# The last sequence of a Mamba and mixture-of-experts kernel: its out-projection in banks of its own, the expert lists merged at other places, the residual loaded ahead of the stores, the shared expert behind the indices

## The chip, the cores and the metric

One core of a Trainium2 chip runs the whole program. The metric is the device time of one execution in microseconds (us). Engines are named as in the profile: PE (TensorE matmuls), PEld (its weight loads), DVE (VectorE), ACT (ScalarE), POOL (GpSimd), SP (SyncE, which issues most DMAs).

## What is computed

Eight sequences of 512 tokens with 256 features pass one layer. The attention half is a Mamba-style scan; the second half is a mixture of 64 experts of which each token takes six.

```python
x = x + mamba(layernorm(x))          # in-proj, conv, scan in tiles of 128 tokens, gate, out-proj
h = layernorm(x)
scores = sigmoid(h @ gate_w)         # router, 64 experts in 8 groups: best 4 groups, then best 6 experts
y = sum over the 6 chosen experts of weight * (silu(h @ w_gate[e]) * (h @ w_up[e])) @ w_down[e]
    # each expert keeps only its first CAP = 48 tokens over all sequences, in token order
shared = (silu(h @ ws_gate) * (h @ ws_up)) @ ws_down
x = x + y + shared
```

## The kernel before, in words

Work comes in iterations `it` from -1 to 8 (`NSEQ` = 8). Iteration `it` runs stage A (layer norm, in-projection, convolution) of sequence `it + 1`, stage B (the scan, four tiles `j` of 128 tokens) of sequence `it`, and stage C (out-projection, second layer norm, router, shared expert) of sequence `it - 1`. The order inside an iteration is written out by hand for each engine, so each engine meets its instructions in program order and semaphores (`wait_ge`) hold it until another engine is done. Iteration 7 has stages B and C, iteration 8 has only stage C of the last sequence, number 7. Below, "sequence 7" is this last one.

On PE, `SLOTS` gives the order of the projections of stages A and C, and they take the two PSUM banks `bR0` and `bR1` in turn (`BANK`), so that each waits for the reader of the one before it in its bank. For stage C the slots are `ssq` (sum of squares of the gated scan output, for its RMS scale), `sel` (the one-hot choices of the sequence before, transposed), `out0` and `out1` (out-projection of two tiles each), `router`, `gate`, `up`, `down0`, `down1` (shared expert). The transposes `LN2a` and `LN2b` of the normalised rows `xr` go to bank `bTR`. The other banks belong to the scan (`bXT`, `bSEG`, `bSM`, `bCS`, `bY`).

On DVE, stage C is `mean_square` (reads `ssq`; POOL raises it to the power -0.5, `root`), `residual` (x1 = scale * out-projection + residual row), `ln2_in` (statistics; POOL again takes a root), `ln2_out` (writes `xr`), `route_groups`, `shared`, `choose_groups`, `shared_out`, `choose_experts`, `expert_weights_of`.

The capacity of 48 needs, for each expert, its first 48 tokens over all sequences. `choose` writes a key for each chosen token into `keys`, `take` draws the 48 largest keys of a pair of sequences with six rounds of MAX8 and MATCH_REPLACE8 (`ROUNDS` = 6). At the end `gather_lists` joins the lists of sequences 0 to 5 with the keys of sequence 6 into `cat` (a part of tile `sz`), `merge` draws 48 out of these 800 columns in six rounds that stand between the steps of iteration 8, and behind it `choose` and six rounds over 48 + 512 columns of `keys` add sequence 7. Their result becomes the indices `idxT`. Only then can the routed experts begin: POOL gathers token rows by index, PE runs 32 pairs of experts (`turn_tokens`, `gate_up`, `turn_hidden`, `down`, `combine`; four `token_rows` steps before and between the first ones), and POOL adds the results to the output by 24 indirect DMAs (`scatter`), each of which waits for the one before.

On SP, iteration `it` issues `load_residual` (`xres`), the loads of stage A, and `store_c` (rows `xr`, then outputs `yo`, of sequence `it - 1`); iterations 7 and 8 also load expert weights into tiles that the scan has given up. `ln2_out` waits until the rows of the sequence before are stored.

## Time and profile before

| what | value |
|---|---|
| median of 3 runs | 768.55 us (768.3 to 769.61) |
| profiled execution, its own time | 772.37 us |
| its span in the profile | 770.6 us |
| PE busy | 618.2 us (80%) |
| DVE busy | 523.6 us (68%) |
| ACT busy | 292.5 us (38%) |
| POOL busy | 266.0 us (35%) |
| mean granted clock of PE | 0.898 |

The profiled execution took 1.8 us outside its span and was 3.8 us slower than the median. Busy shares are averages over stages. In the trace iteration 7 runs from about 512 to 566 us, iteration 8 (the last sequence alone) to 607 us, the indices are made by 618 us, and the routed experts fill the rest. The granted clock is given as a share of 2.4 GHz: 0.50 is the lower level, 1.2 GHz, and 1.00 the upper.

### The profile page before, as it was taken

The page shows a single profiled execution, that of the slowest core. Times are in us where ns is not written, and L with a number is a line of the kernel's source. Part 1 is how long each engine was busy: PE and PEld are TensorE (multiplying, and loading weights), DVE is VectorE, ACT ScalarE, POOL GpSimd, SP SyncE. Part 2 cuts the span into 40 slices and gives each one's busy share as a digit, 9 for nine tenths or more (in the row PEclk, how much of TensorE's full clock was granted, in tenths as well). Part 3 has the DMA queues.
Part 4 walks back from the last instruction along what each step waited for, and adds up shares of the span by engine and source line. Part 5 has one row for each costly group of instructions (what it writes and reads, how often), then busy time and mean ns, then how long its engine had stood idle before and what let it go on. Part 6 is the DMA issues. An engine that isn't in the chain of part 4 may idle for free.

```text
span 770.6 us, 11322 instructions
## 1 busy us (share of the span) xinstructions
PE 618.2 (80%) x3217; PEld 413.6 (54%) x3217; DVE 523.6 (68%) x1588; ACT 292.5 (38%) x704; POOL 266.0 (35%) x278
## 2 busy tenths in 40 slices
PE   3758798989988989998889899897865189767860
PEld 2326466657655655764566576565653176444530
DVE  1635748886897888689788868977687936434510
ACT  3344444454553345455334545423201025333420
POOL 3132433342523334143233425233212053456632
PEclk9988998899998989999998999998896669989975
DMA  9000200102102010210201020044052139865422
GB/s 297 12 1 1 62 1 1 36 1 90 35 0 91 0 34 0 89 34 0 89 0 34 0 89 7 0 127 116 1 173 69 62 86 269 225 178 109 71 28 28
DMA packets 37360, 49.09 MB, mean 64 GB/s; under 512 B 4064, under 2 KB 32448, under 8 KB 37184
## 3 DMA queue, kind: packets, MB, share of 16 engines
q1 hardware_dynamic: 32320, 40.17, 16.9%
q0 software_dynamic: 4992, 8.39, 6.2%
q8 instruction: 16, 0.26, 0.1%
q14 instruction: 32, 0.26, 0.1%
HBM read 34.63 MB, written 12.88 MB: 62 GB/s over the span
## 4 chain that ended last, share of the span: by engine, by line
DVE 34%; PE 31%; issue 14%; DMA 12%; ACT 5%; POOL 1%; DVEq 1%; POOLq 0%; ACTq 0%; SPq 0%
DMA out_y<-cth,sidxi 11%; PE bR L595 9%; DVE acc L1312 6%; PE bR L610 4%; PE bY L551 2%; DVE acc L1315 2%; DVE dtv L1291 2%; PE bY L552 2%; PE bSEG L505 2%; DVE first L1520 2%; DVE keys L1523 1%; DVE sc L1413 1%; DVE xr L1261 1%; PE bCS L538 1%; PE bY L554 1%
## 5 line engine op out<-in xcount | busy, mean ns | idle before, releaser
L595 PE MATMUL bR<-front 128*128 128x512 f32 x288 | 155.6, 678 | 27.8 <-DVE acc L1315 26.0
L595 PEld LDWEIGHTS bR<-front 128*128 128x128 f32 x288 | 56.5, 211 | 88.7 <-issue 50.5
L1125 POOL TENSOR_TENSOR xc<-cth,acc 128x512 f32<-128x512 f32 x40 | 51.0, 1275 | 143.7 <-ACT cth L851 143.1
L1312 DVE SCALAR_TENSOR_TENSOR acc<-bR,cw,acc 128x511 f32<-128x511 f32 x80 | 59.8, 747 | 22.7 <-ACT acc L844 19.7
L1132 POOL TENSOR_TENSOR sq<-sq 128x256 f32<-128x256 f32 x32 | 23.3, 727 | 122.2 <-ACT sq L918 122.2
L610 PE MATMUL bR<-wout,g 128*128 128x256 f32 x256 | 63.2, 409 | 2.6 <-DVE ms L1380 2.6
L1221 POOL DMA_INDIRECT out_y<-cth,sidxi x24 | 38.3, 1596 | 63.5 <-ACT cth L1038 29.0
L610 PEld LDWEIGHTS bR<-wout,g 128*128 128x128 f32 x256 | 52.3, 207 | 11.6 <-DVE ms L1380 3.4
L551 PE MATMUL bY<-xc,dskip_diag 128*128 128x128 f32 x256 | 54.4, 296 | 0.9 <-ACT csT L894 0.9
L552 PE MATMUL bY<-Wt,xd 128*128 128x128 f32 x256 | 51.4, 284 | 0.0
L1116 POOL TENSOR_TENSOR Wt<-Ex,cbm 128x512 f32<-128x512 f32 x32 | 42.3, 1321 | 19.8 <-issue 17.2
L1209 POOL DMA_INDIRECT g<-rows,idxT x32 | 31.3, 978 | 47.4 <-issue 42.7
L551 PEld LDWEIGHTS bY<-xc,dskip_diag 128*128 128x128 f32 x256 | 41.3, 201 | 9.1 <-issue 9.1
L844 ACT ACTIVATE acc<-bR,cb,cw 128x512 f32<-128x512 f32 x40 | 31.1, 777 | 31.7 <-PE bR L595 31.1
L552 PEld LDWEIGHTS bY<-Wt,xd 128*128 128x128 f32 x256 | 41.0, 201 | 0.0
L918 ACT ACTIVATE sq<-bY 128x512 f32<-128x512 f32 x32 | 19.0, 593 | 52.8 <-PE bY L554 42.4
L554 PE MATMUL bY<-csT,S 128*128 128x128 f32 x192 | 37.9, 280 | 0.0
L859 ACT ACTIVATE front<-bR 128x512 f32<-128x512 f32 x32 | 19.1, 597 | 46.8 <-PE bR L595 46.7
L1371 DVE TENSOR_TENSOR g<-bY,sz 128x512 f32<-128x512 f32 x32 | 22.1, 690 | 21.4 <-ACT sq L918 20.7
L908 ACT ACTIVATE xd<-bXT,dth 128x128 f32<-128x128 f32 x128 | 36.5, 378 | 0.0
L849 ACT ACTIVATE cth<-acc 128x512 f32<-128x512 f32 x40 | 25.0, 625 | 29.5 <-DVE acc L1315 29.1
L1345 DVE SCALAR_TENSOR_TENSOR cs<-sm,ec 128x256 f32<-128x256 f32 x24 | 32.5, 1353 | 2.8 <-ACT ec L884 2.8
(232 smaller groups left out, 1341.5 us busy)
## 6 DMA issues: line engine op xcount, KB each, us to landing
rows<-xr SPq DMA_DIRECT2D x8, 640.0 KB, 3.3
front<-in_x SPq DMA_DIRECT2D x8, 512.0 KB, 3.7
xres<-in_x SPq DMA_DIRECT2D x8, 512.0 KB, 6.0
out_y<-yo SPq DMA_DIRECT2D x8, 512.0 KB, 4.9
wgu<-in_w_gate SPq DMA_DIRECT2D x12, 192.0 KB, 4.2
wgu<-in_w_up SPq DMA_DIRECT2D x12, 192.0 KB, 4.4
wdr<-in_w_down SPq DMA_DIRECT2D x12, 192.0 KB, 5.4
front<-in_w_gate SPq DMA_DIRECT2D x10, 192.0 KB, 4.4
```

Source lines behind the costliest of these rows:

```text
L551: mm(bY[:, h * P:(h + 1) * P], dskip_diag[:, h], xc[:, par, h, tile], start=True, stop=False)
L552: last = mm(bY[:, h * P:(h + 1) * P], xd[:, b, h], Wt[:, b, h], start=False, stop=(j == 0))
L554: last = mm(bY[:, h * P:(h + 1) * P], S[:, b, a], csT[:, b, h], start=False, stop=True)
L595: last = mm(dst[:], win[:, k, m * P:(m + 1) * P], xnT[:, k, :], start=(k == 0), stop=(k == KD - 1))
L610: last = mm(dst[:, half * D:(half + 1) * D], g[:, par, h, j * P:(j + 1) * P], wout[:, h], start=(h == 0), stop=(h == H - 1))
L908: last = fn(xd[:, j % 2, h], bXT[:, h * HD:(h + 1) * HD], ACT.Copy, scale=dth[:, par, j * H + h:j * H + h + 1])
L1116: tt(Wt[:, b], Ex[:, b], cbm[:, b].rearrange("p (o q) -> p o q", o=1).to_broadcast([P, H, P]), ALU.mult).then_inc(w_ready, 1)
L1125: tt(xc[:, par, c], cth[:, n % 2], acc[:, n % 2], ALU.mult).then_inc(xc_ready, 1)
L1209: nc.gpsimd.indirect_dma_start(out=xg[:, n], out_offset=None, in_=rows[:, :], in_offset=bass.IndirectOffsetOnAxis(ap=idxT[:, i:i + 1], axis=0)
L1221: nc.gpsimd.indirect_dma_start(out=out[:, :], out_offset=bass.IndirectOffsetOnAxis(ap=sidxi[:, t:t + 1], axis=0), in_=oc[:, t % 4], in_off ...
L1312: stt(a[:, k:L], src[:, 0:L - k], cw[:, c, 3 - k:4 - k], a[:, k:L], ALU.mult, ALU.add).then_inc(conv_step, 1)
L1345: stt(cs[:, b], sm[:, b, N:2 * N].rearrange("p (o n) -> p o n", o=1).to_broadcast([P, H, N]), 0.25, ec[:, b, 0:H].rearrange("p (h o) -> p ...
```

## The change

Four things, all at the end of the program.

- The out-projection, `ssq` and the choices of sequence 7 leave `bR0` and `bR1`: tiles 0 and 1 go to `bXT`, tiles 2 and 3 to `bSEG`, `ssq` to `bSM` between them (`last_out`), the choices to `bTR`.
- `cat` holds only the lists of sequences 0 to 5, 288 columns. `gather_lists` and four rounds over it stand in iteration 7, the other two in iteration 8. Sequence 6 is added in `merge_seven` by six rounds over 560 columns of `keys` and four small instructions on 48 columns. `last_sequence` gives the DVE order of iteration 8.
- SP loads the residual rows of sequence 7 in iteration 7, before the stores of sequence 6.
- `shared` and `shared_out` of sequence 7 move behind the indices, and so do `down0` and `down1` on PE.

```diff
-        cat = part(2 * (2 * PAIRS * CAP + L), "sz", E)...
+        cat = part(2 * (2 * PAIRS * CAP), "sz", E)...
+        six = ktok[0:E]
...
-                if hasC:
+                if hasC and not (isinstance(it, int) and it == NSEQ):
                     load_residual(it - 1)
...
                 if isinstance(it, int) and it == NSEQ - 1:
                     for i in range(KEPT, KEPT + FRONT_HOMES):
                         expert_weights(i)
-                if isinstance(it, int) and it == NSEQ:
+                    load_residual(NSEQ - 1)
+                if hasC:
+                    store_c(it - 1)
+                if isinstance(it, int) and it == NSEQ - 1:
                     for i in range(KEPT + FRONT_HOMES, WRING):
                         expert_weights(i)
-                if hasC:
-                    store_c(it - 1)
...
+            def last_out(par):
+                s = NSEQ - 1
+                pe.wait_ge(xd_ready, at(s, TILES, TILES - 1))
+                pe.wait_ge(g_ready, at(s, TILES, 1))
+                out_tile(bXT, par, 0)
+                out_tile(bXT, par, 1).then_inc(early_ready, 1)
+                pe.wait_ge(ex_ready, at(s, TILES, TILES - 1))
+                pe.wait_ge(g_ready, at(s, TILES, 2))
+                out_tile(bSEG, par, 2)
+                pe.wait_ge(ss_ready, at(s, TILES, TILES - 1))
+                pe.wait_ge(cb_ready, at(s, TILES, TILES - 1))
+                for j in range(TILES):
+                    last = mm(bSM[:, j:j + 1], ss[:, par, j * P:(j + 1) * P], ones[:, 0:1], start=True, stop=True)
+                last.then_inc(projC_ready, 1)
+                pe.wait_ge(g_ready, at(s, TILES, 3))
+                out_tile(bSEG, par, 3).then_inc(projC_ready, 2)
...
             def turn_hidden(i):
                 pe.wait_ge(ehs_ready, i + 1)
-                if i >= 2:
+                if i < 2:
+                    pe.wait_ge(yo_ready, 1 + at(NSEQ - 1, 2, 1))
+                else:
                     pe.wait_ge(ht_copied, i - 1)
...
             token_rows(0)
+            for name in ("down0", "down1"):
+                slot_wait(pe, name, NSEQ - 1, False, True, (False, True))
+                finish(NSEQ - 1, 1, name)
             token_rows(1)
...
+            def merge_seven(rounds):
+                if 0 in rounds:
+                    wait_read(dve, "sel", NSEQ - 2)
+                    merge_link(cp(keys[0:E, 0, 0:CAP], six))
+                first_of(keys[0:E], kfirst[0:E], rounds)
+                if ROUNDS - 1 not in rounds:
+                    return
+                merge_link(ts(six, kfirst[0:E], float(L), float(L), ALU.is_le, ALU.mult))
+                merge_link(stt(six, kfirst[0:E], 0.0, six, ALU.is_gt, ALU.mult))
+                merge_link(tt(kfirst[0:E], kfirst[0:E], six, ALU.add))
+                merge_link(cp(keys[E:P, 0, 0:CAP], kfirst[0:E]))
...
+            def last_sequence(c, ch):
+                choose_experts(c - 1, held[0])
+                mean_square(c)
+                expert_weights_of(c - 1, held[0])
+                held[0].done()
+                residual(c, 0)
+                residual(c, 1)
+                ln2_in(c)
+                choose(c - 1, 0, bR[BANK["sel"]])
+                merge_six(range(4, 5))
+                ln2_out(c)
+                merge_six(range(5, ROUNDS))
+                merge_seven(range(4))
+                route_groups(c, ch)
+                choose_groups(c, ch)
+                choose_experts(c, ch)
+                expert_weights_of(c, ch)
+                merge_seven(range(4, ROUNDS))
...
                     read_small(it, 2)
                     decays(it, 2)
-                if isinstance(it, int) and it == NSEQ:
-                    merge(range(3, 5))
+                if last:
+                    gather_lists()
                 if hasC:
                     route_groups(c, ch)
+                if last:
+                    merge_six(range(2))
...
                     decays(it, 3)
+                if last:
+                    merge_six(range(2, 4))
                 if hasC:
                     shared(c, ch)
...
             cp(idxT[:], tokT[:]).then_inc(idx_ready, 1)
+            shared(NSEQ - 1, chains[0])
+            chains[0].done()
...
                     same_token(i // LOT * PER_LOT + i % LOT)
+                if i == 0:
+                    shared_out(NSEQ - 1)
                 weight_of(i)
```

PE, from the last shared-expert matmul of sequence 6 to the first transposes of `xr` of sequence 7; before:

```order
L626 MATMUL bR0<-wsd,hs 128x256
L604 MATMUL bR0<-ones,ss 128x1 [waits ss_ready,yo_ready]
L604 MATMUL bR0<-ones,ss 128x1 x3
L635 MATMUL bR1<-ident,sel 64x128 [waits yo_ready,sel_ready]
L635 MATMUL bR1<-ident,sel 64x128 x3
L610 MATMUL bR0<-wout,g 128x256 [waits g_ready,ssq_read]
L610 MATMUL bR0<-wout,g 128x256 x7
L610 MATMUL bR1<-wout,g 128x256 [waits g_ready,keys_ready]
L610 MATMUL bR1<-wout,g 128x256 x7
L576 MATMUL bTR<-ident,xr 128x128 [waits trC_copied,x2_ready]
```

The same place after the change:

```order
L632 MATMUL bR0<-wsd,hs 128x256
L604 MATMUL bXT<-wout,g 128x256 [waits g_ready,xd_ready]
L604 MATMUL bXT<-wout,g 128x256 x7
L604 MATMUL bSEG<-wout,g 128x256 [waits g_ready,ex_ready]
L604 MATMUL bSEG<-wout,g 128x256 x3
L657 MATMUL bSM<-ones,ss 128x1 [waits cb_ready,ss_ready]
L657 MATMUL bSM<-ones,ss 128x1 x3
L604 MATMUL bSEG<-wout,g 128x256 [waits g_ready]
L604 MATMUL bSEG<-wout,g 128x256 x3
L641 MATMUL bR1<-ident,sel 64x128 [waits yo_ready,sel_ready]
L579 MATMUL bTR<-ident,xr 128x128 [waits trC_copied,x2_ready]
```

The out-projection (`wout,g`) no longer waits for DVE's reading of `ssq` and `keys`; `ssq` and the choices now stand behind three and four of its tiles. Each row of a matmul here is two records in the profile.

DVE, from the end of `choose_experts` of sequence 6 to the statistics of sequence 7; before (the row `kfirst<-sz` is one round of `merge`):

```order
L1476 SCALAR_TENSOR_TENSOR xr<-tmp,wrec 128x4x64 [waits c_step]
L1380 TENSOR_SCALAR ms<-bR0 128x4 [waits projC_ready]
L1506 TENSOR_TENSOR keys<-bR1,rank_rev 64x512 [waits selt_ready]
L1548 MEMSET sz 64x1 x6
...
L1540 MAX kfirst<-sz 64x8 [waits merge_step]
L1542 MATCH_REPLACE sz<-kfirst,sz 64x800 [waits merge_step]
L1392 SCALAR_TENSOR_TENSOR x1<-bR0,rms,xres 128x256 [waits yo_ready,xres_loaded,projC_ready,rms_root,merge_step]
L1392 SCALAR_TENSOR_TENSOR x1<-bR0,rms,xres 128x256
L1540 MAX kfirst<-sz 64x8
L1542 MATCH_REPLACE sz<-kfirst,sz 64x800 [waits merge_step]
L1392 SCALAR_TENSOR_TENSOR x1<-bR1,rms,xres 128x256 [waits projC_ready,merge_step]
```

After:

```order
L1416 TENSOR_SCALAR ms<-bSM 128x4 [waits projC_ready]
L1518 TENSOR_REDUCE wsum<-tmp 128x4 [waits sel_ready]
L1519 RECIPROCAL wrec<-wsum 128x4 [waits c_step]
L1520 SCALAR_TENSOR_TENSOR xr<-tmp,wrec 128x4x64 [waits c_step]
L1436 SCALAR_TENSOR_TENSOR x1<-bXT,rms,xres 128x256 [waits yo_ready,early_ready,xres_loaded,rms_root]
L1436 SCALAR_TENSOR_TENSOR x1<-bXT,rms,xres 128x256
L1436 SCALAR_TENSOR_TENSOR x1<-bSEG,rms,xres 128x256 [waits projC_ready]
...
L1550 TENSOR_TENSOR keys<-bR1,rank_rev 64x512 [waits selt_ready]
L1584 MAX ktok<-sz 64x8
L1586 MATCH_REPLACE sz<-ktok,sz 64x288 [waits merge_step]
L1296 TENSOR_SCALAR xr<-x1,mvc,nwc 128x256 [waits ln2_root,rows_stored,merge_step]
```

No list work stands ahead of the residual sums any more; `ms` moved ahead of the expert weights of sequence 6, and the keys of sequence 6 behind the statistics.

PE, from the indices to the first expert; before:

```order
L721 MATMUL bY<-tokT,sq 128x8 x5
L751 MATMUL bSM<-ident,tokP 128x128 [waits packed_ready]
L751 MATMUL bSM<-ident,tokP 128x128 x3
L751 MATMUL bCS<-ident,tokP 128x128 [waits packed_ready]
L751 MATMUL bCS<-ident,tokP 128x128 x3
```

After:

```order
L751 MATMUL bY<-tokT,sq 128x8 x5
L781 MATMUL bSM<-ident,tokP 128x128 [waits packed_ready]
L781 MATMUL bSM<-ident,tokP 128x128 x3
L632 MATMUL bR1<-wsd,hs 128x256 [waits hs_ready]
L632 MATMUL bR1<-wsd,hs 128x256
L632 MATMUL bR0<-wsd,hs 128x256 [waits hs_ready,gate_read]
L632 MATMUL bR0<-wsd,hs 128x256
L781 MATMUL bCS<-ident,tokP 128x128 [waits packed_ready]
L781 MATMUL bCS<-ident,tokP 128x128 x3
```

The four matmuls of `down0` and `down1` of sequence 7 now stand between the first and the second `token_rows`.

## Rows read from the trace of the kernel before

**Rows 1.** The chain that ended last (start us, us, what), 560 to 642 us.

```profile
567.85 12.80 issue
...
641.53 6.54 DMA out_y<-cth,sidxi
```

**Rows 2.** Instructions of DVE in order of time, 566 to 582 us.

```profile
566.60 0.15 DVE L1380 TENSOR_SCALAR ms<-bR 128x4 f32<-128x4 f32 x1
...
567.29 0.56 DVE L1548 MEMSET sz<- 64x1 f32 x6
...
569.22 0.42 DVE L1560 TENSOR_SCALAR sz<-keys 64x512 f32<-64x512 f32 x1
...
570.39 0.99 DVE L1540 MAX8 kfirst<-sz 64x8 f32<-64x800 f32 x1
...
572.49 0.99 DVE L1540 MAX8 kfirst<-sz 64x8 f32<-64x800 f32 x1
...
578.39 1.41 DVE L1247 BATCH_NORM_STATS2 st6c<-x 128x6 f32<-128x256 f32 x4
...
581.80 1.69 DVE L1261 TENSOR_SCALAR xr<-x,mvc,nwc 128x256 f32<-128x256 f32 x4 [1.19 <-POOL nwc L1139]
```

**Rows 3.** Instructions of PE in order of time, 514 to 584 us.

```profile
514.16 7.13 PE L610 MATMUL bR<-wout,g 128*128 128x256 f32 x32
...
557.08 0.46 PE L551 MATMUL bY<-xc,dskip_diag 128*128 128x128 f32 x2 [0.95 <-ACT csT L894]
...
559.83 1.89 PE L626 MATMUL bR<-wsd,hs 96*128 96x256 f32 x8
562.84 1.05 PE L604 MATMUL bR<-ones,ss 128*128 128x1 f32 x8 [1.11 <-DVE yo L1499]
...
583.54 1.12 PE L576 MATMUL bTR<-ident,xr 128*128 128x128 f32 x4 [8.28 <-DVE xr L1261]
```

**Rows 4.** The DMA issue of the rows of sequence 6, with its time to landing.

```profile
rows<-xr SPq DMA_DIRECT2D x1, 640.0 KB, 3.3
```

**Rows 5.** Instructions of DVE in order of time, iteration 7.

```profile
547.27 0.61 DVE L1361 SCALAR_TENSOR_TENSOR S<-S,ec,bCS 128x128 f32<-128x128 f32 x2
550.77 0.69 DVE L1371 TENSOR_TENSOR g<-bY,sz 128x512 f32<-128x512 f32 x1 [2.88 <-ACT sq L918]
...
560.76 0.69 DVE L1371 TENSOR_TENSOR g<-bY,sz 128x512 f32<-128x512 f32 x1 [1.60 <-ACT sq L918]
```

**Rows 6.** Instructions of DVE in order of time, 591 to 610 us.

```profile
591.42 0.29 DVE L1412 TENSOR_SCALAR lex<-lex 128x256 f32<-128x256 f32 x1 [3.85 <-issue]
...
596.19 0.68 DVE L1485 SCALAR_TENSOR_TENSOR gth<-gth,bR 96x512 f32<-96x512 f32 x1
...
598.87 0.39 DVE L1437 MAX8 m8g<-gsx 128x8 f32<-128x12 f32 x4 [0.16 <-DVE keys L1567]
...
601.46 1.42 DVE L1499 SCALAR_TENSOR_TENSOR yo<-bR,x 128x256 f32<-128x256 f32 x4
602.79 0.59 DVE L1460 MAX8 m8e<-tmp 128x8 f32<-128x64 f32 x4
...
607.48 0.69 DVE L1506 TENSOR_TENSOR keys<-bR,rank_rev 64x512 f32<-64x512 f32 x1
608.20 0.74 DVE L1540 MAX8 kfirst<-keys 64x8 f32<-64x560 f32 x1
...
609.81 0.74 DVE L1540 MAX8 kfirst<-keys 64x8 f32<-64x560 f32 x1
```

**Rows 7.** Groups of DVE by form, 500 to 620 us.

```profile
L1520 DVE MAX8 first<-keys 128x8 f32<-128x512 f32 x6 | 4.1, 689 | 0.5 <-DVE keys L1523 0.5
```

**Rows 8.** Stretches (length, busy us of PE, PEld, DVE, ACT, POOL; clock, DMA share, GB/s).

```profile
629.00:631.00 2.00, 2.00 (x12) 2.00 (x11) 1.67 (x10) 0.60 (x1) 1.19 (x2) 0.53 0.50 133
631.00:633.00 2.00, 2.00 (x19) 1.51 (x18) 0.00 (x0) 1.28 (x4) 0.94 (x1) 1.00 0.31 82
```

**Rows 9.** The page, groups of instructions: the scatters of the routed experts.

```profile
L1221 POOL DMA_INDIRECT out_y<-cth,sidxi x24 | 38.3, 1596 | 63.5 <-ACT cth L1038 29.0
```

More of the change, by code:

```diff
@@ L597, in project, with out_tile @@
                 last.then_inc(projA_ready, 1)
+            def out_tile(dst, par, j):
+                for h in range(H):
+                    last = mm(dst[:, j % 2 * D:(j % 2 + 1) * D], g[:, par, h, j * P:(j + 1) * P],
+                              wout[:, h], start=(h == 0), stop=(h == H - 1))
+                return last
             def finish(s, par, name):
@@ L607, in finish @@
                     for half in range(2):
-                        j = 2 * int(name[3]) + half
-                        for h in range(H):
-                            last = mm(dst[:, half * D:(half + 1) * D], g[:, par, h, j * P:(j + 1) * P],
-                                      wout[:, h], start=(h == 0), stop=(h == H - 1))
+                        last = out_tile(dst, par, 2 * int(name[3]) + half)
                 elif name == "router":
@@ L676, in fill @@
                             finish(it - 1, 1 - par, name)
+                if isinstance(it, int) and it == NSEQ:
+                    last_out(1 - par)
+                    fill("sel", "LN2a", "LN2b")
+                    wait_read(pe, "sel", NSEQ - 2)
+                    fill("router", "gate", "up")
+                    turn_choices(NSEQ - 1, bTR)
+                    return
                 if hasB:
@@ L1379, in mean_square @@
                 c_ready(s, "ssq")
-                ts(ms[:], bR[BANK["ssq"]][:, 0:TILES], 4.0 / DI, 4.0 * RMS_EPS, ALU.mult, ALU.add
+                src = bSM if isinstance(s, int) and s == NSEQ - 1 else bR[BANK["ssq"]]
+                ts(ms[:], src[:, 0:TILES], 4.0 / DI, 4.0 * RMS_EPS, ALU.mult, ALU.add
                    ).then_inc(ssq_read, 1)
@@ L1388, in residual @@
                         dve.wait_ge(yo_ready, 1 + at(s - 1, 2, 1))
-                c_ready(s, f"out{half}")
+                if isinstance(s, int) and s == NSEQ - 1:
+                    src = [bXT, bSEG][half]
+                    if half == 0:
+                        dve.wait_ge(early_ready, 1)
+                    else:
+                        c_ready(s, "out1")
+                else:
+                    src = bR[BANK[f"out{half}"]]
+                    c_ready(s, f"out{half}")
                 for q in range(2):
                     j = 2 * half + q
-                    last = stt(x1[:, j], bR[BANK[f"out{half}"]][:, q * D:(q + 1) * D], rms[:, j:j + 1],
+                    last = stt(x1[:, j], src[:, q * D:(q + 1) * D], rms[:, j:j + 1],
                                xres[:, j], ALU.mult, ALU.add)
@@ L1581, in iteration @@
                 ch = Chain(dve, c_step, c, C_CHAIN) if hasC else None
+                last = isinstance(it, int) and it == NSEQ - 1
+                if isinstance(it, int) and it == NSEQ:
+                    chains.append(ch)
+                    last_sequence(c, ch)
+                    return
                 if hasB:
@@ L1585, in iteration @@
                     mean_square(c)
-                    choose(c - 1, par)
+                    choose(c - 1, par, bR[BANK["sel"]])
                 if hasA:
@@ L1596, in iteration @@
                         take(k, range(2))
-                    if isinstance(it, int) and it == NSEQ:
-                        gather_lists()
-                        merge(range(2))
                     residual(c, 0)
@@ L1602, in iteration @@
                         take(k, range(2, 4))
-                    if isinstance(it, int) and it == NSEQ:
-                        merge(range(2, 3))
                     residual(c, 1)
@@ L1639, in iteration @@
                     decays(it, 3)
+                if last:
+                    merge_six(range(2, 4))
                 if hasC:
                     shared(c, ch)
-                    if isinstance(it, int) and it == NSEQ:
-                        merge(range(5, ROUNDS))
                     choose_groups(c, ch)
@@ L1651, in iteration @@
                     z_silu(a, ap, 1)
+                if last:
+                    shared_out(c)
+                    held.append(ch)
+                    return
                 if hasC:
```

29 lines of the change are left out of this document (12 added, 17 removed).

## The prediction

> **What bounds the kernel now.** I read the chain that ended last first, backwards from its end. From 641.53 us on it goes through the scatters of the routed experts [rows 1], 24 in a row on POOL, each behind the one before [rows 9]. Every step of that part waits for something of its own part (a gather, expert weights in a freed slot, the scatter before), so I take it as a block that starts when the indices exist. Nothing in it is tied to an absolute time. So the question is how much earlier the first scatter starts.
>
> Ahead of it, the last sequence runs alone. The chain shows 12.80 us of issue from 567.85 us, between POOL's root for the RMS scale and its root for the layer norm [rows 1]. DVE in order of time says what fills it: from 567.29 us it joins lists, and two rounds of the merge over 800 columns stand ahead of the first residual sum, a third between the two sums; the statistics begin at 578.39 us and `xr` at 581.80 us [rows 2]. PE meanwhile is idle for 8.28 us before it can transpose `xr` at 583.54 us [rows 3]. Then PE and ACT hold DVE up (3.85 us idle before `lex` at 591.42 us), and from there to `keys` at 607.48 us DVE is busy alone [rows 6].
>
> **The start of the last sequence.** PE ends the shared expert of sequence 6 at 559.83 + 1.89 = 561.72 us [rows 3]. After the change the out-projection follows at once, since its gated tiles are ready (the last `g` is written at 560.76 + 0.69 us [rows 5]). Its 32 records took 7.13 us at the full clock [rows 3], 1.78 a tile: three tiles end at 567.07, `ssq` (1.05 us [rows 3]) at 568.12, the fourth tile at 569.90 us. So `ssq`, which before ran at 562.84 us, is late by 4.2 us, and DVE waits for it: `choose_experts` of sequence 6 is done near 565.6 us (`ms` at 566.60 us [rows 2], less about 1 us of expert weights), and `mean_square` moved ahead of the expert weights. This is the new wait, and what stands behind it are those weights, the row store of sequence 6 on SP, and the residual sums. From `ms` to the end of POOL's root took 567.85 - 566.60 = 1.25 us [rows 1, 2], so the sums start at 569.4 us. The two pairs take 1.7 us together (their bank is ready at 569.90), giving 571.1 us for the statistics; before it was 578.39. From there to `xr` was 581.80 - 578.39 = 3.41 us. The new contents of that gap are `choose` (0.7) and one round over 288 columns. MAX8 takes 0.69 us for 512 columns, 0.99 for 800 and 0.74 for 560 [rows 2, 6, 7]. On that line 288 columns cost 0.45, and rounds of 2.10 us (800) and 1.61 us (560) give 1.05 us. The vector is given at about 573.3, so DVE reaches `xr` at 575.1 instead of 574.5 us, and PE's transposes, 1.74 us later [rows 2, 3], start at 576.8 us. Before: 583.54. That is 6.7 us gained.
>
> **The residual load and the stores.** The residual rows of sequence 7 arrive long before 569 us; they leave the SP queue behind the stores, where they gained nothing visible, since DVE was busy with lists. But the rows of sequence 6 are now issued only at about 569.5 us, and `xr` waits for them. They landed in 3.3 us [rows 4], so at 572.8, 2.3 us before they are needed: no cost. The weight loads of `xc` start some 2 us later than before and are needed near 650 us.
>
> **Iteration 7.** 1.93 us of `gather_lists` (569.22 - 567.29 [rows 2]) and 2.1 us for two rounds now stand ahead of the state update at 547.27 us, which moves to 551.3. DVE was idle for 2.88 us before `g` at 550.77 [rows 5], so `g` moves to 551.9, 1.2 us late. PE needs state and `g` for its last tile at 557.08 us, so this is covered. Two more rounds follow; DVE then reaches the last `g` near 560.9 instead of 560.76 us, where it had 1.60 us of idle time [rows 5]. Cost: 0.1 us, and that is swallowed by the wait for `ssq`. Were the cover gone, all of it (6.1 us) would land on the path.
>
> **From `xr` to the keys.** Transposes, copies and router take as long as before, 591.42 - 583.54 = 7.88 us: PE is idle about 6 us ahead of them instead of 8, and I take the lower clock level again. `lex` is then ready at 584.7 us. DVE fills the gap with the last MAX8 (0.45), a copy, and four rounds of 1.61 us, and ends at 584.0, 0.7 us early. From `lex` to `keys` took 607.48 - 591.42 = 16.06 us. Out go `shared` and the last round with its copy (598.87 - 596.19 = 2.68) and `shared_out` (602.79 - 601.46 = 1.33); in come a round and a half of 560 columns (1.61 + 0.77) and four small instructions of about 0.21 us: 3.2 us. So 15.3 us, and `keys` comes at 600.0 instead of 607.48 us. Gain at this point: 7.5 us. The six rounds behind it, the transposes and the indices do not change.
>
> **Behind the indices.** `shared` (1.3 us) runs on DVE while PE makes `tokP`: hidden. `shared_out` and the output store have slack too: DVE waits for PE and ACT before the first `activate`, and the first scatter, which waits for that store, is over 15 us off. But `down0` and `down1` stand on PE between `token_rows` 0 and 1, where PE is the chain until the first scatter. They took 1.89 us at the upper level [rows 3]; at the lower one, which PE is granted until 631 us [rows 8], twice that, 3.8 us. PE works without a pause through the added matmuls, so the upper level should come after fewer of the matmuls behind them, and each of those then takes half. Bounds: 0.5 us (nearly all given back) to 3.8 us (none). I take 1.9, as if the added work ran at the upper level.
>
> The Trainium skill (TensorE: Matmul & The Clock Gate, "What's actually happening") says that the clock is raised by time spent busy, and that how many matmuls fall into the low stretch depends on their spacing. By that rule the price is 1.9 us and the total 763.0 us; without it 3.8 us and 764.9 us. The trace shows the rise [rows 8] and not what would have moved it, so no row of before decides between them.
>
> **The sum.** 6.7 at the transposes, 0.8 more until the keys, 1.9 back: 5.6 us. Against the profiled execution's own 772.37 us that is 766.8 us; this execution was 3.8 us above the median, in a part that the change leaves alone as far as I can tell, so against the median of 768.55 us it is 763.0 us.
>
> **Rivals.**
> - Full price of the moved matmuls and dearer rounds. The clock stays low as long as before (3.8 instead of 1.9), and rounds over 288 columns cost as much as the 512-column ones of `take` (1.75 us): 0.7 us more ahead of `xr`, 0.2 behind it. Gain 2.8 us, 765.7 us. For it: nothing between 64 and 512 columns was timed. Against it: the straight line through 512, 560 and 800. Chance 0.17.
> - A gentler tail: the clock rises early enough to pay for `down`, or earlier scatters meet less weight traffic. Gain 7 us, 761.5 us. Chance 0.17.
> - The last sequence starts earlier but the end does not follow: the first scatter's turn is set by gathers and by the output store, now issued near 620 us among the gathers, or the scatters meet the weight loads at a worse time. The first scatter took 6.54 us to land, where the whole part has (770.6 - 641.53) / 24 = 5.4 us for each [rows 1, 9], so it matters what they meet. If six of the 24 lose a microsecond each, the gain is gone: 768.5 us. Chance 0.08.
> - Slower: the inserted list work lands on the path of iteration 7. It decides from the point where DVE comes to the state update more than some 3.5 us late against PE's last tile at 557.08 us: 1.93 plus two rounds is 4.0 us, of which DVE's idle time takes 2.88. At 1.75 us a round the four rounds and `gather_lists` are 8.9 us, and without cover the time is 768.55 - 5.6 + 8.9 = 771.9 us. Against it: the idle times of 2.88 and 1.60 us, and that DVE then waits for `ssq` anyway. Chance 0.07.
>
> A further mechanism is inside the range: if PE were granted the upper level at the transposes of `xr`, DVE's rounds would bind at 584.0 us, and 0.7 us more is gained.
>
> **How the numbers follow.** The forecast has the other 0.51, with its own range of 762.0 to 764.3 us (bounds of the moved matmuls and half a microsecond of scatter). The range over the cases is 760.5 to 766.6 us: it takes in the cheap tail and the full-price case and leaves out the last two and the edges, 0.2 together. 0.2% of this kernel, 1.5 us, is about what a measurement can tell from no change; faster than 767.0 us are the first three cases and a little of the fourth, 0.84; within 0.2%, 0.08; slower, 0.08.
>
> **What would show it.** In the profile after: PE's out-projection in one piece from 561.7 us with `ssq` ending at 568.1; DVE idle about 2.5 us before `ms`; transposes of `xr` at 576.8; `lex` at 584.7 with less than 1 us idle ahead of it; `keys` at 600; indices at 610.7; first scatter at about 636 us; and from there to the end the same 129 us. It is wrong if `ms` comes well after 568 us, if `xr` waits for the row store, if iteration 7 ends late (last `g` after 561.5 us), or if the part behind the first scatter is not the same length.

## The result, and the profile after

The changed kernel took 762.65 us (median of 19 runs) where the kernel before took 769.18 in the same comparison: ratio 0.9921, 95% interval 0.9903 to 0.994, so 6.1 us faster (0.0079 of 769.18), between 4.6 and 7.5. A second comparison gave 0.9934 (0.9914 to 0.9954). The forecast was 763.0 us and 5.6 us.

The two profiled executions differ by more, 757.8 us of span against 770.6, and this is not all the change's. DVE and PE in order of time, after, from the end of iteration 7:

```profile
548.38 0.69 DVE L1406 TENSOR_TENSOR g<-bY,sz 128x512 f32<-128x512 f32 x1
...
557.62 0.69 DVE L1406 TENSOR_TENSOR g<-bY,sz 128x512 f32<-128x512 f32 x1
...
563.35 0.16 DVE L1416 TENSOR_SCALAR ms<-bSM 128x4 f32<-128x4 f32 x1 [1.13 <-PE bSM L657]
...
564.65 0.88 DVE L1436 SCALAR_TENSOR_TENSOR x<-bXT,rms,xres 128x256 f32<-128x256 f32 x2
565.44 0.87 DVE L1436 SCALAR_TENSOR_TENSOR x<-bSEG,rms,xres 128x256 f32<-128x256 f32 x2
566.34 1.41 DVE L1282 BATCH_NORM_STATS2 st6c<-x 128x6 f32<-128x256 f32 x4
...
569.07 0.44 DVE L1584 MAX8 ktok<-sz 64x8 f32<-64x288 f32 x1
...
570.10 1.38 DVE L1296 TENSOR_SCALAR xr<-x,mvc,nwc 128x256 f32<-128x256 f32 x4
...
579.42 0.29 DVE L1456 TENSOR_SCALAR lex<-lex 128x256 f32<-128x256 f32 x1 [0.96 <-DVE keys L1586]
...
594.99 0.68 DVE L1550 TENSOR_TENSOR keys<-bTR,rank_rev 64x512 f32<-64x512 f32 x1
```

```profile
555.46 1.89 PE L632 MATMUL bR<-wsd,hs 96*128 96x256 f32 x8
557.18 3.62 PE L604 MATMUL bXT<-wout,g 128*128 128x256 f32 x16
560.64 1.89 PE L604 MATMUL bSEG<-wout,g 128*128 128x256 f32 x8
562.37 0.95 PE L657 MATMUL bSM<-ones,ss 128*128 128x1 f32 x8
563.18 1.97 PE L604 MATMUL bSEG<-wout,g 128*128 128x256 f32 x8
...
571.53 1.13 PE L579 MATMUL bTR<-ident,xr 128*128 128x128 f32 x4 [5.95 <-DVE xr L1296]
...
605.78 2.73 PE L751 MATMUL bY<-tokT,sq 128*128 128x8 f32 x12 [0.69 <-DVE idxT L1752]
608.79 2.08 PE L781 MATMUL bSM<-ident,tokP 128*128 128x128 f32 x8 [0.28 <-DVE tokP L1757]
610.66 3.28 PE L632 MATMUL bR<-wsd,hs 96*128 96x256 f32 x8
613.78 1.06 PE L781 MATMUL bCS<-ident,tokP 128*128 128x128 f32 x8
```

PE's last shared-expert matmul of sequence 6 ended at 557.35 us here, at 561.72 before [rows 3], though nothing ahead of iteration 7 was changed. Measured from that end, which I call the mark, traces can be compared. Every trace of this study gives the following distances (us from the mark; "indices" is the cast of `idxT`, "rest" runs from the first scatter to the end of the span):

| kernel | mark | `ms` | statistics | transposes of `xr` | `lex` | `keys` | indices | indices to first scatter | rest |
|---|---|---|---|---|---|---|---|---|---|
| before | 561.72 | 4.88 | 16.67 | 21.82 | 29.70 | 45.76 | 56.31 | 23.50 | 129.07 |
| changed | 557.35 | 6.00 | 8.99 | 14.18 | 22.07 | 37.64 | 48.19 | 23.61 | 128.65 |
| changed, again | 558.21 | 6.00 | 8.99 | 14.18 | 22.06 | 37.61 | 48.17 | 23.59 | 129.93 |
| load late | 563.36 | 6.01 | 16.08 | 21.27 | 29.15 | 44.73 | 55.27 | 23.46 | 127.21 |
| load alone | 559.51 | 4.87 | 16.66 | 21.81 | 29.70 | 45.75 | 56.30 | 20.95 | 128.84 |
| shared banks | 560.65 | 3.56 | 13.89 | 19.04 | 26.92 | 42.50 | 53.05 | 22.89 | 126.01 |
| lists back | 557.75 | 6.01 | 13.86 | 19.05 | 27.04 | 42.62 | 53.17 | 24.49 | 127.59 |
| shared expert back | 563.05 | 6.01 | 9.00 | 14.19 | 22.08 | 40.37 | 50.93 | 23.10 | 128.22 |
| `down` left out | 561.74 | 6.00 | 8.99 | 14.18 | 22.06 | 37.63 | 48.18 | 21.35 | 129.03 |
| `ssq` early | 558.41 | 4.80 | 8.75 | 13.95 | 21.83 | 37.39 | 47.95 | 23.73 | 129.11 |
| PE busy ahead | 560.28 | 6.00 | 8.99 | 14.18 | 22.06 | 37.62 | 48.11 | 20.12 | 128.39 |
| both, first | 559.08 | 4.80 | 8.76 | 13.94 | 20.90 | 36.47 | 47.43 | 21.67 | 128.32 |
| both, second | 561.42 | 3.57 | 8.75 | 13.94 | 20.90 | 36.46 | 46.95 | 21.64 | 129.79 |
| lists alone | 557.64 | 4.81 | 15.07 | 20.23 | 28.10 | 46.40 | 56.95 | 23.46 | 125.05 |

From the statistics to the indices the distances repeat within 0.05 us where the code is the same (`ms` alone does not: 4.80 and 3.57 in two traces with the same code up to there; the reason stands with iteration 7 below). The mark, the stretch to the first scatter and the rest do not; they are where executions differ. So a part's worth is read from the distances, and the ratios say whether the whole time agrees; their intervals reach 1.4 to 3 us to either side.

Where did the gain come from? The statistics come at 9.0 instead of 16.7 us: the list work that filled 567 to 574 and 575 to 577 us [rows 2] is gone from there, and PE's out-projection stands directly behind the mark, where PE had waited (1.11 us for DVE ahead of `ssq` [rows 3], and 1.77 us ahead of the choices, for which the profile names no releaser but which need DVE's choice of experts). DVE waits 1.13 us for `ssq`, the new wait of the forecast. From `xr` on the two traces run in step, and `lex` to `keys` is 15.57 instead of 16.06 us. At `keys` 8.1 us are gained.

**Iteration 7 in two forms.** Eleven traces have the list work in iteration 7, and they fall into two groups. In five (changed, changed again, `ssq` early, both first, lists alone) DVE reaches the last `g` 0.27 to 0.29 us behind the mark, without idle time ahead of it. In the other six it starts 0.95 or 0.96 us ahead of the mark, as in the kernel before. The load-late kernel, whose code on PE and DVE is that of the changed kernel, is one of the six; its mark is at 563.36 us:

```profile
562.40 0.69 DVE L1405 TENSOR_TENSOR g<-bY,sz 128x512 f32<-128x512 f32 x1 [0.20 <-ACT sq L952]
...
569.37 0.16 DVE L1415 TENSOR_SCALAR ms<-bSM 128x4 f32<-128x4 f32 x1 [2.36 <-PE bSM L656]
```

There the list work delays nothing (0.20 us of idle time are left of 1.60), and DVE waits 2.36 us for `ssq`. In the five, PE's granted clock fell from the upper level some 15.6 us ahead of the mark instead of 18.9 to 19.5 (in the changed kernel it was 1.00 from 536 to 540 us and 0.95 from 540 to 542 us). PE, and the mark with it, then came about 1.1 us earlier against DVE's work. The statistics do not tell the two groups apart where DVE waits for PE's out-projection: 8.99 or 9.00 us in both.

### The profile page after: what moved, and what is told of

It is laid out like the page before. It is cut to its first block, busy times and chain, and to the rows that moved or that the text cites. A ratio compares the mean times of both kernels' runs of the same rounds, so it can differ in the third digit from the quotient of the medians.

```text
span 757.8 us, 11343 instructions
## 1 busy us (share of the span) xinstructions
PE 605.8 (80%) x3217; PEld 406.5 (54%) x3217; DVE 524.7 (69%) x1606; ACT 292.4 (39%) x704; POOL 266.6 (35%) x278
## 4 chain that ended last, share of the span: by engine, by line
DVE 38%; PE 28%; issue 14%; DMA 12%; ACT 5%; POOL 2%; DVEq 1%; ACTq 0%; POOLq 0%; SPq 0%
DMA out_y<-cth,sidxi 9%; PE bR L598 8%; DVE acc L1347 6%; PE bR L604 3%; DMA g<-rows,idxT 3%; DVE dtv L1326 2%; DVE first L1564 2%; DVE keys L1567 2%; DVE acc L1350 2%; PE bY L554 2%; DVE sc L1457 2%; PE bR L632 2%; PE bSEG L508 1%; DVE xr L1296 1%; PE bY L555 1%
## 5 line engine op out<-in xcount | busy, mean ns | idle before, releaser
L598 PE MATMUL bR<-front 128*128 128x512 f32 x288 | 153.0, 668 | 26.1 <-DVE acc L1350 24.3
L1167 POOL TENSOR_TENSOR sq<-sq 128x256 f32<-128x256 f32 x32 | 23.6, 736 | 117.5 <-ACT sq L953 117.5
L604 PE MATMUL bR<-wout,g 128*128 128x256 f32 x224 | 51.4, 389 | 1.7 <-DVE ms L1416 1.7
L604 PEld LDWEIGHTS bR<-wout,g 128*128 128x128 f32 x224 | 43.0, 195 | 8.3 <-DVE ms L1416 2.2
L1174 POOL TENSOR_TENSOR nw<-ve,exponent 128x4 f32<-128x4 f32 x8 | 8.9, 1115 | 71.7 <-DVE ve L1291 71.7
```

Source lines behind the costliest of these rows:

```text
L598: last = mm(dst[:], win[:, k, m * P:(m + 1) * P], xnT[:, k, :], start=(k == 0), stop=(k == KD - 1))
L604: last = mm(dst[:, j % 2 * D:(j % 2 + 1) * D], g[:, par, h, j * P:(j + 1) * P], wout[:, h], start=(h == 0), stop=(h == H - 1))
```

## The experiments

**The old order on SP, alone undone.** `load_residual(7)` back behind the stores of sequence 6:

```diff
-                if hasC and not (isinstance(it, int) and it == NSEQ):
+                if hasC:
                     load_residual(it - 1)
-                    load_residual(NSEQ - 1)
...
```

> The changed kernel with SP's old order at the end: the residual rows of sequence 7 are issued behind the stores of sequence 6. Theory (each part only counts while the others clear its way): the load is issued about 1 us behind the rows (which went out at 564.5 us in the trace after the change) and lands about 6 us later, near 571.6 us, while the residual sums could start at 564.65. They wait some 7 us, and the gain is gone: 769.5 us. Rival (what my prediction assumed of the old place, that it cost nothing): the load is hidden, 762.7 us.

Measured 769.31 us, ratio 1.0013 (0.998 to 1.0046): by the ratio all of the gain is gone; the distances leave 1.0 us of it at the indices (56.31 and 55.27). DVE, with its wait in brackets:

```profile
577.75 0.88 DVE L1435 SCALAR_TENSOR_TENSOR x<-bXT,rms,xres 128x256 f32<-128x256 f32 x2 [7.22 <-DMA xres<-in_x]
```

The statistics are 7.1 us later than in the changed kernel. By the distances the load's place is worth more than any other part, given the rest; the ratios of this kernel and the next two (1.0013, 1.0 and 1.002) do not tell them apart.

**The same SP order on the kernel before.**

```diff
                     for i in range(KEPT, KEPT + FRONT_HOMES):
                         expert_weights(i)
+                    load_residual(NSEQ - 1)
+                if hasC:
+                    store_c(it - 1)
...
```

> The kernel before with SP's new order alone (residual rows of sequence 7 issued in iteration 7, ahead of the stores). Theory: the first residual sum waits for DVE's list work and not for the load, so nothing moves: 769 us (ratio 1.000 to the kernel before). Rival: the load was late there too, and up to 2 us are gained: 767 us.

Measured 769.25 us, ratio 1.0002 (0.9978 to 1.0026), every distance up to the indices as before. Alone the edit is worth nothing. The margin was small: in the kernel before, the load was issued at 567.70 us and landed 6.1 us later, at 573.8, and DVE's first residual sum started at 574.60 us.

**Banks shared again.**

```diff
-                    last_out(1 - par)
-                    fill("sel", "LN2a", "LN2b")
+                    fill("ssq", "sel", "out0", "out1", "LN2a", "LN2b", "router", "gate", "up")
...
                 held[0].done()
+                choose(c - 1, 0, bR[BANK["sel"]])
                 residual(c, 0)
```

> The changed kernel with sequence 7's sums of squares, choices and out-projection in bR0 and bR1 in the old order, and the keys of sequence 6 written before the residual sums (the second bank needs it). Theory (own banks let the out-projection fill PE while DVE chooses experts): out0 can start only when ssq has been read and the choices are turned, about 562.9 us instead of 557.4, so its last tile ends near 569.9 instead of 565 us: 4 us lost, 766.7 us. Rival (the new wait for ssq eats what the banks give): ssq is early again, DVE no longer waits, and the time stays at 762.7 us.

Measured 767.62 us, ratio 1.0 (0.9974 to 1.0026); statistics 4.9 us later. PE after its mark at 560.65 us:

```profile
561.76 1.05 PE L613 MATMUL bR<-ones,ss 128*128 128x1 f32 x8 [1.11 <-DVE yo L1533]
564.39 0.60 PE L641 MATMUL bR<-ident,sel 128*64 128x128 f32 x4 [1.58 <-issue]
564.83 8.76 PE L604 MATMUL bR<-wout,g 128*128 128x256 f32 x32
```

It waits for `yo` and for the choices, and then the out-projection takes 8.76 us where it took 6.9 (four tiles of 1.73) in the changed kernel, where it follows without a pause. The loss is 0.9 us more than expected, and two errors partly cancel in it: the out-projection started sooner than I had expected (4.2 us behind the mark instead of 5.5) and was slower. The granted clock says why it was slower. Stretches of this kernel (columns as in [rows 8]; the clock is the third number from the end):

```profile
565.00:567.00 2.00, 2.00 (x7) 1.65 (x7) 1.01 (x2) 0.00 (x0) 0.46 (x1) 0.63 0.30 109
567.00:569.00 2.00, 2.00 (x6) 1.53 (x6) 0.00 (x0) 0.00 (x0) 0.00 (x0) 0.51 1.00 346
```

The kernel before has the same, in the row of its out-projection:

```profile
566.81 8.46 PE L610 MATMUL bR<-wout,g 128*128 128x256 f32 x32 [0.47 <-DVE ms L1380]
```

and in its clock: 0.51 from 566 to 568 us and 0.52 from 568 to 569.5. In the changed kernel it is 1.00 from 557 to 565 us.

In all four traces with shared banks (before, load alone, shared banks, lists alone) PE fell to the lower level 4.3 to 4.9 us behind the mark, after its pauses. In the ten with own banks it worked on without a pause and stayed at the upper level until 11.7 us behind the mark at the least. So some 1.6 us (8.76 less the 7.13 of the upper level [rows 3]) of what the own banks are worth here is clock and not waiting. In the kernel before, the list work hid this. This trace is one of the six in which the last `g` was not late; with a late one PE waits 2.35 us ahead of `ssq` instead of 1.11 (lists alone), and I estimate from these two that the loss would be 1.2 us more.

**The lists back in iteration 8.**

```diff
-                if last:
-                    gather_lists()
...
                 held[0].done()
+                gather_lists()
+                merge_six(range(2))
                 residual(c, 0)
+                merge_six(range(2, 3))
                 residual(c, 1)
```

> The changed kernel with the joining of the lists and the rounds over 288 columns back in iteration 8, at the places of the old merge (joining and two rounds ahead of the first residual sum, one between the sums, one ahead of xr, two behind it). Theory (iteration 7 hid them): 1.9 + 0.2 + 3 rounds of 1.03 us on DVE between the expert weights and the statistics, 5.2 us lost, 767.9 us; the last g of iteration 7 at the same distance from PE's last tile. Rival (they cost iteration 7 something, or DVE's idle 1.1 and 1.0 us in iteration 8 take part of them): at most 3 us lost, 765.7 us or less.

Measured 767.74 us, ratio 1.002 (0.9994 to 1.0046); statistics 4.9 us later, `keys` 5.0, where the moved work is 5.2. The theory holds: iteration 7 hid this work. The ratio has 6.6 us more than 0.9934 would give; of that 0.9 stands behind the indices in this trace (24.49 us), where the clock rose late, and the rest is inside the intervals.

**The lists alone.** The changed kernel with the other three parts undone (edits as in the experiments around this one):

```diff
+                    fill("ssq", "sel", "out0", "out1", "LN2a", "LN2b", "router", "gate", "up", "down0", "down1")
...
+                shared(c, ch)
...
+                shared_out(c)
```

> The list part alone: the changed kernel with the other three parts undone (late load, shared banks, shared expert ahead of the indices). Theory (it only pays with the others): the residual sums are then held by the load, the statistics come at 16.1 us behind the last shared-expert matmul of sequence 6 (before: 16.7), and the six rounds over 560 columns cost DVE more between lex and keys (18.3 instead of 16.1 us): keys at 47.4 instead of 45.8 us, 1.7 us slower than the kernel before, ratio 1.002. Rival (taking the rounds over 800 columns out of iteration 8 is the heart of the change): 3 us faster than before, ratio 0.996.

Measured 770.36 us, ratio 1.0035 (1.0002 to 1.0067). The residual sums wait 6.50 us for the load:

```profile
570.88 1.79 DVE L1422 SCALAR_TENSOR_TENSOR x<-bR,rms,xres 128x256 f32<-128x256 f32 x4 [6.50 <-DMA xres<-in_x]
```

1.6 us are won at the statistics and 2.2 lost between `lex` and `keys`, where the rounds over 560 columns stand beside `shared` and `shared_out`: `keys` comes 0.6 us later than before (45.76 to 46.40), where I expected 1.7. Alone, this part gains nothing, and the runs have it slower, if only just.

**The shared expert back ahead of the indices.**

```diff
                 route_groups(c, ch)
+                shared(c, ch)
                 choose_groups(c, ch)
+                shared_out(c)
...
-            shared(NSEQ - 1, chains[0])
```

> The changed kernel with the shared expert of sequence 7 back ahead of the indices (shared behind route_groups, shared_out behind choose_groups, down0 and down1 behind up). Theory A (the moved matmuls cost next to nothing behind the indices, because PE's clock rises sooner): DVE's 1.4 + 1.3 us come back onto the path, 2.6 us lost, 765.3 us, and in the trace the first scatter stands 23.5 us behind the cast of the indices, as with them. Theory B (they cost 1.9 us there, as predicted): 0.8 us lost, 763.4 us, and the distance is 21.7 us.

Measured 764.88 us, ratio 0.9966 (0.9937 to 0.9996): 2.5 us more than 0.9934 would give (0.0032 of 769), as theory A has it, but the interval also holds B. The trace: `keys` 2.73 us later, first scatter 23.10 us behind the indices, nearer the 23.5 of A than the 21.7 of B. Since this distance differs between executions of equal code, one trace does not decide.

**`down0` and `down1` left out behind the indices.**

```diff
             token_rows(0)
-            for name in ("down0", "down1"):
-                slot_wait(pe, name, NSEQ - 1, False, True, (False, True))
-                finish(NSEQ - 1, 1, name)
```

> The changed kernel without the matmuls down0 and down1 of sequence 7 behind the indices; the output of sequence 7 is left without its shared expert (x1 stands in for the product). Everything else is as in the changed kernel. Theory A (the matmuls raise PE's clock sooner and pay for themselves): the first scatter stands 23.5 us behind the cast of the indices, as with them (23.6), PE at the lower level until some 12 us behind the indices, and the time stays at 762.7 us. Theory B (a price of 1.9 us, as predicted): 21.7 us and 760.8 us. Full price at the lower level: 20 us and 759 us.

Measured 762.41 us, ratio 0.9912 (0.9886 to 0.9938), 0.7 to 1.7 us under the changed kernel's two ratios, with intervals that overlap. The distance was 21.35 us, near theory B. But one trace does not settle it. PE:

```profile
613.17 2.08 PE L781 MATMUL bSM<-ident,tokP 128*128 128x128 f32 x8 [0.28 <-DVE tokP L1757]
615.03 1.91 PE L781 MATMUL bCS<-ident,tokP 128*128 128x128 f32 x8
616.74 0.63 PE L760 MATMUL bXT<-ident,g 128*128 128x128 f32 x2
618.00 0.48 PE L760 MATMUL bXT<-ident,g 128*128 128x128 f32 x2 [0.63 <-ACT g L1042]
618.41 0.88 PE L771 MATMUL bSEG<-wgu,g 128*64 128x192 f32 x8
```

Here the clock reaches the upper level just ahead of 618 us (0.61 from 617.5 to 618 us, 1.00 behind it), 8.7 us behind PE's first work at 609.17. In the kernel before it came 13.6 us behind (from 617.28 to about 631 us [rows 8]), and in the load-alone kernel, whose code is the same behind the indices as before, 6.8 us behind. In the changed kernel, where PE's first work was at 604.79, it came 8.7 us behind (0.50 from 612 to 613 us, 0.77 from 613 to 614, 1.00 behind it).

All traces with PE idle ahead of the indices, each group in order of where the granted clock rose (us behind PE's first work):

| | clock rises | indices to first scatter |
|---|---|---|
| without the two steps there | 6.8, 8.7, 12.8, 13.5, 13.6 | 20.95, 21.35, 23.10, 23.46, 23.50 |
| with them | 7.2, 8.4, 8.6, 8.7, 8.9, 10.5 | 22.89, 23.46, 23.59, 23.61, 23.73, 24.49 |

The distance follows the rise: each microsecond later costs 0.4 to 0.5 us. Where it comes at the same point, 8.7 us, the two steps cost 2.3 us (21.35 and 23.61). Over all traces the means are 22.5 and 23.6 us, a price of 1.2; the rise comes 2.4 us sooner in the mean with the steps there, which at 0.4 to 0.5 us for each accounts for the other half. So the price lies between none and some 2 us, by where the rise falls. That the steps themselves bring the sooner rise is not shown: with five and six traces and this spread the mean price is uncertain by about 1 us, and two of the five without them rose as early.

**PE kept busy ahead of the indices.**

```diff
+            warm = lambda n: [mm(bCS[:], strict[:], datri[:, 1].rearrange("p h q -> p (h q)"), start=True, stop=True) for _ in range(n)]
...
+            pe.wait_ge(merge_step, 35)
+            warm(4)
             pe.wait_ge(ktok_ready, 1)
```

> The changed kernel with four more matmuls of 512 columns on PE, into a bank that nothing reads, issued while DVE draws the last keys (from the end of its second round on), so that PE comes to the indices busy. Theory (PE's lower clock level behind the indices costs): tokt, tokp, token_rows 0 and down run at the upper level; in the trace they took 0.3 + 2.7 + 2.1 + 3.1 us at the lower one, so about 3.5 us are gained: 759.2 us, and the first scatter about 20 us behind the indices. Rival (these steps wait for DVE, ACT and the gathers anyway): less than 1 us, 762 us.

Measured 759.0 us (5 runs), ratio 0.9894 (0.9853 to 0.9935). The distance is 20.12 us, 3.5 less, as expected:

```profile
601.87 5.79 PE L664 MATMUL bCS<-datri,strict 128*128 128x512 f32 x8 [8.08 <-DVE keys L1590]
...
608.63 1.50 PE L755 MATMUL bY<-tokT,sq 128*128 128x8 f32 x12 [0.69 <-DVE idxT L1756]
610.42 1.16 PE L785 MATMUL bSM<-ident,tokP 128*128 128x128 f32 x8 [0.28 <-DVE tokP L1761]
611.41 1.89 PE L632 MATMUL bR<-wsd,hs 96*128 96x256 f32 x8
```

Beside the changed kernel's rows, 2.73, 2.08 and 3.28 us became 1.50, 1.16 and 1.89. The ratio is 2 to 3 us under the changed kernel's two, with intervals that overlap, so the trace shows the mechanism and the runs leave its size open.

**The changed kernel again.**

> The changed kernel once more, for a second trace beside the others. In the first, everything ahead of the change ran 4.4 us earlier than in the trace of the kernel before (the last shared-expert matmul of sequence 6 ended at 557.4 instead of 561.7 us). Theory (that part differs between executions of one kernel): it ends at another time here, between 556 and 564 us, while the stretches from there on (to the keys 37.6, to the first scatter 71.8, to the end 200.4 us) repeat within half a microsecond up to the first scatter. Rival (the change shortens what stands ahead of it): 557.4 us again.

Measured 764.55 us, ratio 0.9934. The mark is at 558.21 us, the distances repeat, and only the rest differs, by 1.3 us. The marks of all fourteen traces lie between 557.35 and 563.36 us with no order by kernel (the changed kernel with the load late has 563.36).

**`ssq` behind the first tile.**

```diff
                 out_tile(bXT, par, 0)
+                for j in range(TILES):
+                    last = mm(bSM[:, j:j + 1], ss[:, par, j * P:(j + 1) * P], ones[:, 0:1], start=True, stop=True)
+                last.then_inc(projC_ready, 1)
                 out_tile(bXT, par, 1).then_inc(early_ready, 1)
```

> The changed kernel with the sums of squares (ssq) behind the first out-projection tile instead of behind the third. Theory (the wait of 1.1 us for ssq costs little, because the last out-projection tile ends at 7.8 us behind PE's last shared-expert matmul of sequence 6 either way): ms comes at 4.9 instead of 6.0 us, but the statistics at 8.7 instead of 9.0; 0.3 us gained, 763.2 us where the changed kernel has 763.5. Rival (the new wait is a real loss, as my prediction treated it): 1.1 us gained, 762.4 us.

Measured 762.93 us, ratio 0.9931 (0.9903 to 0.996). `ms` comes 1.2 us sooner, now as soon as DVE is ready for it, and the statistics 0.24, since the last out-projection tile ends at 7.8 us from the mark in either order. The wait for `ssq` was visible and cost 0.24 us.

**A version with all of it.** `ssq` early, `warm(6)` ahead of the transposes of `xr`, `warm(4)` ahead of the indices.

```diff
-                    fill("sel", "LN2a", "LN2b")
+                    fill("sel")
+                    warm(6)
+                    fill("LN2a", "LN2b")
...
+            pe.wait_ge(merge_step, 35)
+            warm(4)
             pe.wait_ge(ktok_ready, 1)
```

> All that helped so far, for a version that beats both: the changed kernel with ssq early, with six extra matmuls of 512 columns on PE ahead of the transposes of xr and four ahead of the indices, all into a bank that nothing reads. Theory: the upper clock level at the transposes and the router takes the wait ahead of lex away (0.96 us, then DVE's rounds bind), ssq early gives 0.3, and behind the indices 3.5 us: 4.8 us less than the changed kernel, 758.7 us; lex at 20.9 us behind the last shared-expert matmul of sequence 6 instead of 22.1, first scatter at 67 instead of 71.8. Rival (extra matmuls end too late and push the transposes): lex no earlier, 3.5 us gained, 760 us.

Measured 761.17 us, ratio 0.9907 (0.9874 to 0.994). `lex` is at 20.90 us as expected. The extra matmuls ahead of the indices ended late, and the indices came at 47.43 instead of 47.0.

In the next one the wait is for step 34:

```diff
-            pe.wait_ge(merge_step, 35)
+            pe.wait_ge(merge_step, 34)
```

> The version with ssq early and extra matmuls on PE, with those ahead of the indices started one step of DVE's rounds earlier (0.8 us), since in the last version they ended 0.4 us too late and pushed the indices. Theory: indices at 47.0 instead of 47.4 us behind the last shared-expert matmul of sequence 6; the first scatter between 20.1 and 21.7 us behind them, by where the clock rises (both were seen), so 67.1 to 68.7 us against 71.8 in the changed kernel: 3 to 4.7 us less than the changed kernel, 758.8 to 760.5 us, ratio 0.988 to 0.990. Rival (the gain of the extra matmuls is luck of the clock in single traces): 763 us, as the kernel with ssq early alone.

Measured 759.6 us (6 runs), ratio 0.9878 (0.9851 to 0.9905); indices at 46.95 us, first scatter 21.64 behind. It is faster than the kernel before, and its ratio is 3 to 4 us under the changed kernel's; its interval touches that of the changed kernel's first comparison at the edge (0.9903) and not that of the second. PE fell back to the lower level once more just ahead of `token_rows` (granted clock 1.00 from 609 to 610 us, 0.50 from 610.5 to 613.5):

```profile
608.60 1.51 PE L757 MATMUL bY<-tokT,sq 128*128 128x8 f32 x12 [0.69 <-DVE idxT L1758]
610.39 2.07 PE L787 MATMUL bSM<-ident,tokP 128*128 128x128 f32 x8 [0.28 <-DVE tokP L1763]
612.26 2.54 PE L632 MATMUL bR<-wsd,hs 96*128 96x256 f32 x8
```

In the kernel with the filler alone it was 1.00 from 610 to 614 us. Why it stayed up there and fell here, I can't tell: the gaps ahead of these rows are the same 0.69 and 0.28 us.

## Why the prediction was right, step by step

- **Start of the last sequence.** Forecast: transposes 6.7 us sooner. Measured 7.6 (21.82 to 14.18). The mechanism was right. `ssq` was read at 6.0 us from the mark instead of 6.4, since a tile took 1.73 us and `ssq` 0.8; `xr` started 3.8 us behind the statistics instead of 4.0 and took 1.38 us instead of 1.69. The forecast took the out-projection at 7.13 us and was silent on the 8.46 of the kernel before; the upper level that it assumed came, as PE no longer paused. The last tile, not `ssq`, set the statistics to within 0.24 us, which the early-`ssq` kernel shows.
- **Load and stores.** That the load had "gained nothing visible" at its old place was right for the kernel before (load alone: ratio 1.0002). What the forecast did not price is what the new place is worth once the rest has moved: 7.1 us. That `xr` would not wait for the row store was right: no DMA wait stands ahead of it.
- **Iteration 7.** Forecast: the state update about 4 us late and covered, the last `g` 0.1 us late. The rounds cost 1.03 us as on the straight line. In six of the eleven traces with this work in iteration 7 the last `g` was not late at all and DVE waited 2.4 us for `ssq` where that wait was there, as forecast (about 2.5). In the other five, both traces of the changed kernel among them, it was 1.2 us late against the mark and the wait was 1.13 us. The prediction named a last `g` after 561.5 us, 0.2 us ahead of the mark, as a sign that it is wrong. The changed kernel shows that sign (0.27 us behind the mark), and it did not matter, because the wait for `ssq` covered both cases; the lists-back kernel has the statistics 4.9 us later for 5.2 us of moved work, so little or nothing of the lists was left on the path of iteration 7.
- **`xr` to `keys`.** Forecast 7.88 and 15.3 us, measured 7.89 and 15.57.
- **Behind the indices.** Forecast price 1.9 us for `down`; 1.2 in the mean of traces, 0.1 in the pair first compared and 2.3 where the clock rises at the same point. That the clock would rise sooner fits the means (in the changed kernel `token_rows` 1 took 1.06 us right behind `down`, against 1.9 where PE is still at the lower level), but it rises anywhere from 6.8 to 13.6 us behind PE's first work. The Trainium skill (TensorE: Matmul & The Clock Gate, "What's actually happening") says that the number of matmuls in the low stretch varies between runs of one kernel. The traces agree in this. That added busy time fixes the price, which is what the forecast took from it, is not shown, since the same code behind the indices gave 23.50 and 20.95 us.
- **The sum.** 8.1 us at `keys` less 1.2 us is 6.9, the runs say 6.1 (4.6 to 7.5), the forecast 5.6. In the pair of traces first compared the first scatter is 8.0 us nearer the mark (79.81 and 71.80). The rest of the program behind the first scatter has no length of its own for this kernel (129.07, and 128.65 and 129.93; 125.05 to 129.79 in the others), so that it stays the same is not contradicted, and not shown to better than its spread. That 763.0 and 762.65 us lie so close is partly luck: the forecast started from a median of 768.55 us, where the comparison gave 769.18, and the gain that it subtracted was 0.5 us short; the two cancel.
- **The rivals.** The full price with dear rounds did not come true: rounds over 288 columns cost 1.03 us. The list work did not land on the path of iteration 7, and the end followed the start. The gentler tail (7 us) is inside the interval of the runs. One trace pair has the price of `down` at 0.1 us as it says, and the mean of 1.2 stands against it; it is not refuted.

## What to carry to other kernels

A wait hides the next one. Undone one at a time, the four parts cost 7.1, 4.9, 5.0 and 2.7 us at `keys`, 19.7 together, though the whole gained 8.1 there; alone, the two parts tried gained nothing or lost. So before dropping an edit that shows nothing, ask what else ends at the same time, and before adding one, work out when every input of the step (bank, load, root, list) is there.

A wait that a trace shows in brackets is not its price: compare it with the latest of the other inputs. Between one profile and another, measure from an event just ahead of the edit, since the start of the program may differ by more than the change.

## What I had not expected of the hardware

- Where PE's granted clock rises differs between executions of equal code (13.6 and 6.8 us behind PE's first work) and moves the stretch from the indices to the first scatter between 23.50 and 20.95 us. A few matmuls whose result nothing reads, issued while PE would be idle, were worth 3.5 us there in one trace and 2 us in two others.
- Pauses of PE can cost more than their length. In the four traces where it waited 1.1 to 2.4 us ahead of `ssq` and 1.6 to 1.8 us ahead of the choices, its clock fell, and the out-projection took 8.31 to 10.17 us; in the ten where it did not wait, 6.9.
- The same kernel's executions spread over 8.7 us (758.21 to 766.89 in 19 runs of the changed one), from the part ahead of the mark (6 us between the traces of all kernels) and the rest behind the first scatter (125.05 to 129.93 us). What makes these two vary is open; it was not tried.
